# Gathering the overflow group last in a sparse graph layer on eight cores

## What was changed

The overflow group's place in the order goes from 9 to 14, the last. All other groups that stood behind it move up by one. `own_x_t`, a scratch tile of the first stage, moves from `t_store[14]` to `t_store[13]`. In the overflow group the four parts of the rows are gathered first and its own columns (`t_store<-own_t`) behind them, and TensorE waits for those columns ahead of the last group's product.

```diff
-OVER_AT = 9
 GROUPS = W + 1
+OVER_AT = GROUPS - 1
...
-        own_x_t = t_store[:, GROUPS - 1]
+        own_x_t = t_store[:, GROUPS - 2]
...
                 if g == OVER_AT:
                     pool.wait_ge(over_at_ready, 1)
-                    pool.wait_ge(over_zeroed, 1)
-                    nc.gpsimd.indirect_dma_start(
-                        out=t_store[:, g], out_offset=None, in_=own_t,
-                        in_offset=bass.IndirectOffsetOnAxis(ap=row_at[:, g:g + 1], axis=0),
-                        bounds_check=last_row, oob_is_err=False).then_inc(t_in, 16)
                 else:
...
+                if g == OVER_AT:
+                    pool.wait_ge(over_zeroed, 1)
+                    nc.gpsimd.indirect_dma_start(
+                        out=t_store[:, g], out_offset=None, in_=own_t,
+                        in_offset=bass.IndirectOffsetOnAxis(ap=row_at[:, g:g + 1], axis=0),
+                        bounds_check=last_row, oob_is_err=False).then_inc(t_in, 16)
...
                 pe.wait_ge(s_ready, g + 1)
-                if g == OVER_AT:
-                    pe.wait_ge(t_in, 16)
                 multiply(t_store[:, g], support[:, g % 2], range(OT)).then_inc(multiplied, 1)
...
             nc.tensor.matmul(ps_turn[:, 0:BANK // 2], ident[:], own_block[:, 0, 0:BANK // 2], start=True, stop=True)
+            pe.wait_ge(t_in, 16)
             pe.wait_ge(s_ready, g + 1)
```

## What the kernel has to compute

```python
def _L0_gnn_ref(x, adjacency, W, b):
    a_hat = adjacency + jnp.eye(adjacency.shape[0], dtype=adjacency.dtype)
    dinv = jnp.sum(a_hat, axis=1) ** (-0.5)
    a_norm = dinv[:, None] * a_hat * dinv[None, :]
    support = x @ W.T + b
    return a_norm @ support
x = _layernorm(x + _L0_gnn_ref(x, adj, L0_gnn_W, L0_gnn_b), axis=-1)
```

## The kernel as it stood

| | before |
|---|---|
| time, median of 3 runs | 285.52 us |
| time of the profiled execution | 284.71 us |
| span of its slowest core (core 1) | 283.1 us |
| spans of the other cores | 274.8 to 282.3 us |
| DMA busy, MB moved | 9 tenths or more from slice 2 to 37 of 40, 89.08 MB |
| VectorE, ScalarE busy | 155.2, 138.4 us |
| TensorE products, GpSimd busy | 152.2, 81.9 us |
| gathers `ring<-rest,row_at` | 60, median 19.9 us from issue to landing |
| gather `t_store<-own_t,row_at` | 1, 20.2 us |

### Profiler output for the unedited kernel

The page is one execution under the profiler, slowest core; times in us unless marked ns, Lnnn a source line. Parts: engine busy times, 40 slices in busy tenths (PEclk is TensorE's granted clock), DMA queues, the critical chain, the costliest instruction groups (busy, mean ns, idle before and its releaser), DMA issues.

```text
span 283.1 us, 3435 instructions; the slowest of 8 cores (274.8 to 283.1 us)
## 1 busy us (share of the span) xinstructions
PE 152.2 (54%) x884; PEld 100.6 (36%) x884; DVE 155.2 (55%) x299; ACT 138.4 (49%) x262; POOL 81.9 (29%) x102
## 2 busy tenths in 40 slices
PE   0055564727467565646629366587766435155860
PEld 0011111112114111234619356577755325055640
DVE  0214444738283968478675767356547651455451
ACT  0764837466573765151551632624448453355441
POOL 8000000000000048364363326446655741400012
PEclk9999996557756775555796686767779755556798
DMA  6999999999999999999999999999999999999701
GB/s 169 306 307 340 348 336 342 342 342 344 336 338 339 342 315 320 327 347 341 346 339 335 345 333 343 338 338 320 342 317 333 334 340 342 336 351 328 272 3 75
DMA packets 13848, 89.08 MB, mean 315 GB/s; under 512 B 2820, under 2 KB 2820, under 8 KB 3256
## 3 DMA queue, kind: packets, MB, share of 16 engines
q0 software_dynamic: 8784, 54.07, 56.4%
q1 hardware_dynamic: 5040, 34.74, 36.9%
HBM read 98.63 MB, written 0.52 MB: 350 GB/s over the span
## 4 chain that ended last, share of the span: by engine, by line
DMA 51%; PE 17%; issue 15%; DVE 10%; POOL 2%; ACT 2%; DVEq 1%; POOLq 1%; SPq 0%; ACTq 0%
DMA ring<-own_t 27%; DMA ring<-rest,row_at 24%; PE ps_out L931 9%; PE ps_out L879 4%; DVE parts L678 4%; DVE t_store L547 3%; ACT junk L463 1%; PE ps_out L974 1%; PE ps_idx L922 1%; POOL dinv L419 1%; DVE support L695 1%; DVE over_scan L648 0%; POOL ring L412 0%; DVE base_w_bias L593 0%; SPq L332 0%
## 5 line engine op out<-in xcount | busy, mean ns | idle before, releaser
L412 POOL DMA_INDIRECT ring<-rest,row_at x60 | 61.9, 1031 | 164.5 <-issue 104.1
L473 ACT ACTIVATE ring<-ring 128x1088 f32<-128x1088 f32 x60 | 66.3, 1108 | 44.2 <-DMA ring<-rest,row_at 44.2
L678 DVE TENSOR_REDUCE parts<-ring 128x1 f32<-128x960 f32 x60 | 68.1, 1148 | 24.7 <-DMA ring<-rest,row_at 18.3
L463 ACT ACTIVATE junk<-ring 128x1024 bf16<-128x1024 f32 x56 | 58.7, 1049 | 37.2 <-DMA ring<-own_t 37.2
L931 PE MATMUL ps_out<-support,t_store 128*128 128x128 f32 x240 | 49.9, 393 | 27.1 <-DVE support L695 27.1
L931 PEld LDWEIGHTS ps_out<-support,t_store 128*128 128x128 f32 x240 | 46.9, 299 | 29.6 <-issue 29.5
L879 PE MATMUL ps_out<-ring,hot 128*32 128x512 f32 x224 | 49.4, 1030 | 0.1
L480 ACT COPY x_t<-ps_turn 128x128 f32<-128x128 f32 x15 | 3.9, 257 | 45.5 <-PE ps_turn L939 45.5
L859 PE MATMUL ps_rank<-marks,before 128*128 128x4 bf16 x14 | 2.3, 164 | 41.8 <-DVE marks L509 41.8
L509 DVE TENSOR_SCALAR marks<-col_abs 128x4 bf16<-128x4 f32 x14 | 2.4, 168 | 39.6 <-ACT junk L463 39.5
L859 PEld LDWEIGHTS ps_rank<-marks,before 128*128 128x128 bf16 x14 | 1.4, 102 | 58.9 <-issue 58.9
(11 more groups left out here) (119 smaller groups left out, 134.0 us busy)
## 6 DMA issues: line engine op xcount, KB each, us to landing
ring<-own_t SPq DMA_DIRECT2D x28, 1024.0 KB, 28.8
own_block<-own_cols SPq DMA_DIRECT2D x4, 1024.0 KB, 33.3
ring<-rest,row_at POOLq DMA_INDIRECT x60, 19.9
base_w_bias<-consts SPq DMA_DIRECT2D x1, 640.0 KB, 19.6
out<-base_w_bias SPq DMA_DIRECT2D x2, 256.0 KB, 2.0
t_store<-own_t,row_at POOLq DMA_INDIRECT x1, 20.2
```

Source lines behind the costliest of these rows:

```text
L412: nc.gpsimd.indirect_dma_start(out=a_load(g, h), out_offset=None, in_=rest[h], in_offset=bass.IndirectOffsetOnAxis(ap=row_at[:, g:g + 1], ...
L463: nc.scalar.activation(junk[:, k % 2], c_tile(k), ACT.Abs, accum_out=col_abs[:, k:k + 1])\
L473: nc.scalar.activation(share, share, ACT.Copy, accum_out=parts[:, g, H + h:H + h + 1])\
L678: nc.vector.tensor_reduce(parts[:, g, h:h + 1], a_part(g, h)[:, 0:V_COLS], AX_X, ALU.add)\
```

## Timing with the edit

Slower: a run takes 1.7% more time than it did.

The changed kernel takes 289.45 us (median of 6 runs, 289.06 to 291.12) beside 285.39 us for the kernel before (6 runs, 284.04 to 286.9). The ratio is 1.0167, with a 95% interval of 1.0137 to 1.0198: 4 to 5 us slower. The forecast was 292.3 us, range 288.0 to 295.0. The profiled execution took 289.57 us; its slowest core, again core 1, has a span of 287.9 us for 283.1 before. Bytes (89.08 MB), packets (13848) and instructions (3435) are those of before. Lines 416 to 985 of the kernel before have numbers one higher now (the sum is L679, the product L932), and the warm-up lines 1001, 1003 and 1005 are now 1000, 1002 and 1004.

The account below looks back on a forecast made before the run. The prediction took DMA to bound the kernel, with the last full part still landing near 270.4 us. TensorE's tail of 10 to 11.3 us instead of 2.8 adds 7 to 8.5, less 1.7 for one overflow row: 292.3 us, range 288.0 to 295.0.

Parts of the forecast that it names:

- the direction: Whole kernel: slower, chance 0.85; within half a per cent 0.07; faster 0.08.
- The tail: From the last full part's landing to the last multiplication: 10 to 11.3 us on TensorE instead of 2.8.
- VectorE's chain: VectorE behind the last full part: 14th group's 2.4 us, four more sums, small sum, power, scaling; multiplication at about 8.5 us.
- The three warm-up sets: TensorE products ahead of the last multiplication, no longer hidden behind landings: 1.02 + 0.59 + 1.02 + 0.59 + 1.10 us, 0.3 to 0.7 more.
- The full group's product: TensorE's products of the 14th group, behind the last full part: 2.0 to 3.6 us.
- The stream: DMA up to the last full part: its bytes and end unchanged, that part still landing near 270.4 us.
- the DMA engine that ends last: End of the DMA stream: a straggler with many full-group rows and few or none of the overflow's 128 slots.
- 1.7 us for one row: End of the stream: if the straggler engine has one overflow row, 1.7 us comes off the 7 to 8.5 us loss.
- The sum: Whole kernel: 7 to 8.5 us more, 1.7 less if the straggler has one overflow row; forecast 292.3 us.
- the forecast's plain case: Moving the overflow last does not bring the last full part forward: it still lands near 270.4 us.
- The way to the other side: Light group fills idle engines, stream ends 3 us sooner, 14th group lands 4.7 us before that, products hide: 283.6 us; faster 0.08.

## Afterwards

### Why the prediction was right about the direction and the tail, and wrong about the stream

**The cause.** The kernel takes 4 to 5 us longer because the light group's whole work now stands behind the last full part. (The last full part is the fourth and last part of the 14th group's rows, the last of the 14 full groups; the light group is the overflow group; warm-up sets are products that nothing reads, ahead of the last product.) The kernel ends when the last group's product has been normalised, and what counts is how much work still has to follow the last full part of rows. With the overflow group tenth and a full group last, that was one sum, one power, one scaling, and the last product started 2.78 us behind that part. With the light group last, its parts have landed by then, so a whole group's work stands in a row behind the last full part: on VectorE the sum and the scaling of the full group and four more sums (4.32 us), on TensorE that group's product (3.48 us), the support and three warm-up sets. The last product starts 10.36 us behind. All figures are of core 1, the slowest, in one profiled execution, where no other core is named. With a full group put back last and the overflow group gathered just ahead of it, the distance was 2.79 us and the ratio to the kernel before 0.9987 (0.9966 to 1.0008), against 1.0167 for the changed kernel. That run settles it: the place at the very end is the cause, not late gathering.

**The tail, forecast at 10 to 11.3 us for 2.8.** Right as a total: 10.36 us, and 10.15 to 11.60 us on the eight cores. That TensorE's queue and not VectorE's sums would bind was right too: with the light group's sums cut from 4.32 to 0.37 us in all, the ratio stayed at 1.0172. The forecast of 8.5 us for VectorE's chain is what was measured once TensorE had less to do: with one warm-up set in place of three the last product waited for VectorE, 8.50 us behind the last full part, and the ratio fell to 1.0096. Two terms on TensorE's side were off. The three warm-up sets were put at 4.6 to 5.0 us (the durations that were added up overlap in the trace) and took 3.88, from 274.22 to 278.10. The full group's product was put at 2.0 to 3.6 us and was near the upper end. By the prediction's own terms the sum is 9.8 to 11.8 us. With that product at its fast end the tail is shorter than any forecast: 8.73 us, as the next paragraph shows.

The full group's product, at the lower level for most of its way, took 3.48 us; the last product, at 2.4 GHz, took 1.95. The Trainium skill, "TensorE: Matmul & The Clock Gate", Part 1, says that the lower level is the default and that activity lifts it; the order of these two products agrees with it. The warm-up sets stand behind the full group's product, so they do nothing for it: it took 2.67 to 3.75 us on the eight cores, where the last product of the kernel before, right behind the warm-up, took 1.95 or 2.02. This is a part of the loss. In the run that gathers the light group's own columns ahead of its parts and is otherwise the changed kernel, four cores did the full group's product in 2.02 us, and their last product started 8.73 or 8.74 us behind the last full part; the other four took 2.55 to 3.46 us for it and started 10.09 to 10.40 us behind. With one warm-up set the distance was 8.5 us on seven cores at either level. So the three sets cost 0.2 us at the higher level, and some 1.9 us together with the lower one. The other 5.7 us of the tail (8.50 - 2.78) is the chain of two groups on VectorE.

**The stream, forecast to bring the last full part at 270.4 us as before, or 1.7 us sooner if its engine had one overflow row.** This is the step that failed. It came at 267.74 us, 2.64 us sooner, and 1.4 to 7.5 us sooner on the eight cores. The prediction took the DMA engine that ends last to be nearly untouched by the overflow rows, and that is wrong. It doesn't say where its 1.7 us for one row come from; one row's 37,376 bytes at a sixteenth of the 340 GB/s of full windows would take an estimated 1.76 us. Two runs measured what the overflow rows do. In the kernel before, with the overflow group's gathers pointed beyond the bound so that they fetch nothing, the last full part came at 266.07 us instead of 270.38, and the kernel took 280.72 us, ratio 0.9841 (0.979 to 0.9891): the overflow rows, tenth in order, cost 4.3 us at the end. In the changed kernel the same edit brought that part from 267.74 to 265.26 us and the ratio from 1.0167 to 1.0072. So on core 1 the move took about half of that cost off the last full part, 4.31 - 2.48 = 1.8 us by these differences and 2.64 us seen directly, and left the rest, although the rows are issued behind it. The share is rough: it rests on one execution of each kernel, and in the mean of the eight cores the overflow rows cost 3.9 us ahead of the last full part and 1.5 us behind it, with single cores from 4.3 to -2.3 us in the second case.

**The sum.** Forecast: 7 to 8.5 us more; the number given, 292.3 us, is 6.8 us above 285.52, which is 8.5 less the 1.7 of one overflow row. Measured on core 1: 7.58 us of tail less 2.64 us of stream, 4.94 us; in the times, 4.06 us by the medians and 4.8 us by the ratio (0.0167 of 285.39). Taken so, the miss of 1.9 us against the 4.94 is half the stream's (2.64 for 1.7) and half the tail's (7.58 for 8.5); against the forecast's plain case, in which the last full part doesn't move, it is the stream's 2.64 us. With no overflow bytes to move, the two orders differ by 287.75 - 280.72 = 7.0 us, nearly the tail alone.

**The way to the other side, 283.6 us.** It needed the last full part some 4.7 us ahead of a stream that itself ended 3 us sooner. The part came 2.64 us sooner and the stream was still 6% busy from 268 to 270 us. Core 5 comes nearest: its last full part came 7.5 us sooner and its last product started at 271.26 for 271.41 us. On that core it took that much to hide the tail.

**What stays open.** Why rows issued 7 to 16 us behind the last full part (issues at 244.39 to 252.89, that part's at 237.12) still hold it up was not isolated; the traces don't tell the single DMA engines apart. One guess is that a DMA engine that is done with its full rows goes on to overflow rows and takes bandwidth from those still at theirs. The windows don't decide it. In the kernel before, 0.51 of the engines busy moved 205 GB/s, 402 for all of them busy, but in the changed kernel 0.06 busy moved 16 GB/s, 267 for all. The Trainium skill, "DMA: Bandwidth & Descriptors", section "Where 436 GB/s comes from", puts the memory's limit for one core at about 358 GB/s, below what its ports carry. The 306 to 351 GB/s in slices 2 to 37 of the page before agree with that as means; a window of 2 us can be above it (368 GB/s from 242 to 244 us). Its section "Why a DMA increments its semaphore by 16 and not by 1" says that the engines of one transfer finish independently and that only the full count means that all data has landed. The tails of 51%, then 7% busy ahead of the last landing in the kernel before agree with it: most engines were done while the part had not landed.

### What to carry to other kernels

Put last the group behind whose last transfer the least work is left, not the group with the fewest bytes. A light group at the end had landed by the time the full one ahead of it was summed, and then both groups' fixed work (sums, power, scaling, products, whose times don't shrink with the rows) stands in a row behind the last transfer: here 10.4 us in place of 2.8. Products that keep TensorE's clock up are free only while it would wait otherwise, and help only what comes behind them. So after any change of order look at whether they still lie in a gap, and ahead of the first product after the wait: here that product came before them and took 3.48 us for 2.02. A small transfer moved behind a large one can give back less than its full cost: about half on core 1 here.

### What the hardware showed that was not expected

An index beyond the bound still makes a packet. With the overflow gathers emptied, the page of the kernel before reads

```profile
DMA packets 13848, 87.14 MB, mean 313 GB/s; under 512 B 3080, under 2 KB 3080, under 8 KB 3464
```

and with them filled it read 13848 packets, 89.08 MB, 2820 of them under 512 B. The number of packets is the same; 260 more are small, which is 52 rows in 5 gathers, and the 1.94 MB that are gone are 52 rows of 37,376 bytes (4 x 8192 for the parts, 512 for the features, 4096 for the columns). So a skipped row costs next to no bytes but keeps its packet, and the difference between two pages gives the rows of a group.

Those 1.94 MB, at the 340 GB/s of the full windows, are an estimated 5.7 us of stream. Without them the last full part came 4.31 us sooner: most of that time was paid for, although these rows are given to the engines with the fewest rows.
